# Two scatters a step in the first attention, each with a wait of its own, in place of three behind one wait

### What is the reference?

```python
x = x + _L0_xattn_ref(_layernorm(x), ctx_768, mask, Wq, Wkv)
x = x + _L0_ffn_ref(_layernorm(x), router_w, router_b, w1, b1, w2, b2)
x = x + _L1_xattn_ref(_layernorm(x), ctx_768, w_q, w_k, w_v, w_out, b_out)
x = x + _L1_ffn_ref(_layernorm(x), w_router, gate_up_proj, down_proj, ...)
# in _L0_ffn_ref:
topk_p, topk_i = jax.lax.top_k(softmax(xf @ router_w + router_b), 2)
rank = jnp.arange(A) - starts[se]
slot = jnp.where(rank < cap, se * cap + rank, E * cap)
buf = jnp.zeros((E * cap + 1, d)).at[slot].set(xf[st])
```

### What does the change do?

```diff
     for b in STEPS:
         for r in rounds_at("rank", b - 1):
             queue += [(r, n, k) for n in round_batches(r) for k in range(2)]
-        some = 3 if b <= NB else len(queue)
+        some = 2 if b <= NB else len(queue)
         plan[b], queue = queue[:some], queue[some:]
@@ GpSimd, front()
-                        if plan[b] and within_batches(b - 1):
+                        if plan[b] and b >= NB - 2 and within_batches(b - 1):
                             pool.wait_ge(o_full, O_USE["pv", b - 1] + 1)
-                        for item in plan[b]:
+                        for k, item in enumerate(plan[b]):
+                            if b < NB - 2 and k == 0 and b % QH != 2:
+                                pool.wait_ge(mf_full, 2 * (b + 2) + 1)
+                            elif b < NB - 2:
+                                pool.wait_ge(cf_done, b + 2)
                             scatter_front(*item)
```

### Where does the old version spend its time?

How to read it: one execution, slowest core, us unless ns; L and a number is a source line. 1 busy time by engine, 2 the same in 40 slices (tenths; PEclk the granted TensorE clock), 3 DMA queues, 4 the chain that set the end, 5 groups by cost and what they waited for, 6 DMA issues and landing times.

```text
span 945.9 us, 30877 instructions
## 1 busy us (share of the span) xinstructions
PE 863.0 (91%) x12294; PEld 726.9 (77%) x12294; DVE 569.9 (60%) x1613; ACT 535.7 (57%) x1132; POOL 449.2 (47%) x544
## 2 busy tenths in 40 slices
PE   7998888988999979999999999999999997898783
PEld 3565555553699958999999999999999987878783
DVE  5788776653023356777777777777777665434442
ACT  2787776541366546666666666666676641226551
POOL 7123443357104044565666556665754344544453
PEclk7999999775999989999999999999999999899998
DMA  5333332101466316531111011101100002253330
GB/s 147 105 113 113 118 106 66 66 32 42 128 194 167 100 33 196 187 132 44 28 30 31 17 30 30 26 21 30 31 21 14 11 3 63 96 162 108 98 96 7
DMA packets 75215, 71.98 MB, mean 76 GB/s; under 512 B 13409, under 2 KB 66984, under 8 KB 74306
## 3 DMA queue, kind: packets, MB, share of 16 engines
q1 hardware_dynamic: 67138, 55.05, 19.8%
q0 software_dynamic: 7136, 14.71, 5.0%
q10 hardware_dynamic: 800, 0.24, 0.1%
HBM read 37.72 MB, written 30.49 MB: 72 GB/s over the span
## 4 chain that ended last, share of the span: by engine, by line
PE 74%; issue 9%; DVE 7%; POOL 4%; ACT 3%; DMA 2%; another core or an unknown queue 1%; SPq 0%; POOLq 0%; ACTq 0%; DVEq 0%
PE of L1105 8%; PE sf L1069 7%; PE jf L1002 6%; PE sf L1054 5%; PE sf L1314 4%; PE mf L1033 4%; PE sf L1270 4%; PE sf L1280 4%; PE jf L1011 3%; PE sf L1011 3%; PE sf L848 2%; PE of L894 2%; PE mf L1092 2%; PE sf L1075 2%; PE jf L1006 1%
## 5 line engine op out<-in xcount | busy, mean ns | idle before, releaser
L717 POOL TENSOR_TENSOR pl<-pT,ph 128x512 bf16<-128x512 f32 x128 | 146.1, 1165 | 126.6 <-DVE ph L1768 126.0
L1774 DVE TENSOR_REDUCE cmxb<-mf 128x8 bf16<-128x1024 f32 x64 | 78.3, 1224 | 53.2 <-PE mf L1092 53.2
L663 POOL DMA_INDIRECT buf<-gu,slots x64 | 63.5, 992 | 88.7 <-PE of L894 71.6
L1616 DVE TENSOR_REDUCE cmx<-mf 128x8 bf16<-128x1024 f32 x64 | 78.3, 1224 | 41.0 <-PE mf L875 32.6
L1460 ACT ACTIVATE pT<-sf 128x1024 f32<-128x1024 f32 x64 | 66.9, 1045 | 25.3 <-PE sf L1075 25.3
L1378 ACT ACTIVATE pTf<-sf 128x1024 f32<-128x1024 f32 x64 | 62.5, 1021 | 28.7 <-PE sf L855 17.1
L1069 PE MATMUL sf<-qTs,kTs 64*128 64x128 f32 x1024 | 75.3, 287 | 0.0
L706 POOL DMA_INDIRECT gb<-eo,slots x56 | 56.6, 1011 | 27.3 <-DMA eo<-rows 14.4
L793 POOL DMA_INDIRECT out<-rows x47 | 45.7, 973 | 47.5 <-DVE rows L2064 37.5
L1069 PEld LDWEIGHTS sf<-qTs,kTs 64*128 64x128 f32 x1024 | 62.9, 189 | 5.7 <-issue 0.2
L1002 PE MATMUL jf<-wo,oT 128*128 128x128 f32 x480 | 60.8, 280 | 0.0
(11 more groups left out here) (282 smaller groups left out, 2671.1 us busy)
## 6 DMA issues: line engine op xcount, KB each, us to landing
buf<-zero SPq DMA_DIRECT2D x12, 516.0 KB, 6.8
ctxT<-in_ctxP SPq DMA_DIRECT2D x32, 192.0 KB, 2.5
rows<-buf SPq DMA_DIRECT2D x47, 129.0 KB
buf<-zero SPq DMA_DIRECT2D x20, 256.0 KB, 3.7
rows<-buf SPq DMA_DIRECT2D x40, 128.0 KB
eo<-rows SPq DMA_DIRECT2D x40, 128.0 KB
gu<-in_gu SPq DMA_DIRECT2D x4, 1024.0 KB
rows<-in_x SPq DMA_DIRECT2D x8, 256.0 KB, 4.9
```

The lines of the kernel that those rows point to most:

```text
L663: nc.gpsimd.indirect_dma_start(out=buf0[:, :], out_offset=bass.IndirectOffsetOnAxis(ap=slots0[:, k, b:b + 1], axis=0), in_=xna0[:, b, :], ...
L717: nc.gpsimd.tensor_tensor(pl[h][:, :, c, :], pT[h][:, :, c, :], ph[h][:, :, c, :], ALU.subtract)\
L1616: nc.vector.reduce_max(to, mf[:, :, :].rearrange("p c (j k) -> p c j k", j=QH), AX.X)\
L1774: nc.vector.reduce_max(cmx1[b % 2][:, :].rearrange("p (r k) -> p r k", r=2)[:, :, 4 * h:4 * h + 4], M1p[:, :, :].rearrange("p r (c k) -> p ...
```

### How fast was the old version?

| | |
|---|---|
| median of 3 runs | 944.05 us |
| profiled execution | 947.74 us, span 945.9 us |
| mean granted TensorE clock | 0.948 of full speed |
| PE (TensorE) busy | 863.0 us, 91% |
| DVE (VectorE) busy | 569.9 us, 60% |
| ACT (ScalarE) busy | 535.7 us, 57% |
| POOL (GpSimd) busy | 449.2 us, 47% |
| scatters of the first attention (L663) | 64, 63.5 us, 992 ns each |
| GpSimd idle just before them | 88.7 us, of which 71.6 behind the weighted values (L894) |

### Did it help?

Faster: a run takes 0.55% less time than it did.

The change makes the kernel faster: 943.75 us median of 42 runs (937.43 to 947.89), beside 948.84 us for the kernel before on the same chips (42 runs, 943.51 to 958.42). The ratio is 0.9945, with a 95% interval of 0.9929 to 0.9961, so about 5.2 us. The forecast was 3.6 us the other way. The 943.75 us lie inside the range that was given in microseconds only because the kernel before took 948.84 us in these runs and not the 944.05 us that the range was worked out from.

A forecast was written before the change was run, and what follows sets the result against it. The prediction took TensorE, ScalarE and VectorE to bound the loop, and ScalarE's wait for GpSimd's roots the stage's end. 5.1 us lost less 1.5 gained made 3.6 us more, 947.7 us, between 943.2 and 950.5.

The forecast's parts named there:

- a loss at the end of the first attention: After the last weighted values: four more scatters on GpSimd push back roots, last routing and next stage, 4 x 1.28 = 5.1 us.
- a small gain in its loop: Loop of the first attention: spreading the scatters gives about 0.3 us a group, some 1.5 us over five groups.
- no engine of the loop waits for the scatters: Loop of the first attention: GpSimd mostly idle, so moving scatters alone moves nothing on the other engines' path, apart from contention.
- the routing work: Loop, groups of four batches: routing starting with the scatters makes most of the 4.1 us growth, 19.9 to 24.0 us.
- The way to the other side: Loop: spreading three scatters in a row gives back 1.8 us in each of four groups, ending at 942.0 us; faster: 0.12.
- TensorE's clock: From 162 us on: the lowered clock could begin or end elsewhere, widening the range on both sides; no size given.

### Why was the prediction wrong?

The prediction took two steps, a loss at the end of the first attention and a small gain in its loop, and gave 5.1 - 1.5 = 3.6 us slower. Measured is 5.2 us faster.

The loss at the end was right. At two a step the queue leaves eight scatters between the last weighted values and the roots of the last group instead of four, at 1.28 us each. From the weighted values to the last scatter the traces show 33.8 us after and 28.7 us before, 5.1 us. Where the change was given three scatters a step again in its last five steps, it was 28.3 us, and the ratio to before was 0.9898 in place of 0.9945.

The step that failed was the gain in the loop, the term of 1.5 us. The prediction said that no engine of the loop waits for the scatters, put most of the 4.1 us by which a group of four batches grows once scatters begin down to the routing work that begins with them, and gave the spreading 1.5 us in all. The loop gained 9.1 us in the two traces. That is six times the term. With all scatters before step 30 left out a group fell from 23.8 to 20.7 us, so the scatters cost 3.0 us of it.

The main cause of the outcome is that scatters issued closely after each other delay the increments by which TensorE tells the other engines that its work is done. Before, three scatters in a row came with a pause in which ScalarE and VectorE did not start on scores that TensorE had ended: in one step 2.45 and 1.94 us, for ScalarE 12.6 us in seven waits between 80 and 162 us. After the change these waits came to 9.2 us, and TensorE's latest increment came 1.9 us after its instruction in place of 2.6. With the scatters of the loop left out, no increment was more than 0.10 us late, ScalarE waited 0.5 us for scores, and the kernel took 0.9854 of its time before: so it is the scatters. That it is how closely they follow each other, three more kernels show. Two scatters a step in one pair, with the old wait kept, gave 0.9918, so the gain doesn't need the new waits. Three a step with a wait in between gave 0.9859, so it doesn't need fewer scatters a step. Three in a row begun at the coarse scores, where six fall within 9 us, gave 1.0143 with waits of up to 3.8 us; in that kernel TensorE's granted clock also fell after the pauses. By what path scatters delay TensorE's increments stays open.

The way to the other side that the prediction named, that three scatters in a row cost the loop its time and spreading them gives back 7.2 us, is what happened, with 9.1 us. Its 1.8 us a group was the right size: for the third and fourth interval between roots the two traces show 47.5 and 44.0 us, 1.75 us each. It could have been weighed higher: the timeline of the kernel before already showed ScalarE and VectorE starting within 0.2 us of each other after a wait that it puts down to "remote", on a core that works with no other, and each time after a third scatter. The prediction looked for an engine that waits for GpSimd by a semaphore and found none. It did not ask why engines waited on for scores that had long ended.

TensorE's clock plays a small part. It was granted in full (2.4 GHz) from 29.0 to 162.1 us before and from 28.7 to 172.1 us after; then came the first stretch at 1.2 GHz, and the last groups of the loop run at it in part in both. Of the 9.1 us, 6.0 were gained before the root of the fifth group (75.19 to 144.79 us before, 73.37 to 136.93 us after), at the full clock in both traces. How the other 3.1 us divide between the clock and the pauses was not measured.

### What carries over to other kernels?

Indirect DMAs from GpSimd aren't free for the rest of the core because nothing waits for them: in this kernel it paid to let no more than two follow directly, by a wait or other work between them. Look in the timeline for several engines that start again at the same moment, long after the instruction that they waited for has ended. When a queue is emptied more slowly, count what it leaves for the end; here that cost 5.1 of 9.1 us, and three a step, spread, had both. When the time of a loop grows as two kinds of work start together, measure with one of them left out before putting the growth down to the other.

### What did the runs show of the hardware?

- A scatter of 128 rows takes GpSimd 0.97 us whether a row has 512 or 64 bytes, and follows the one before at a pitch of 1.28 us.
- Beside scatters TensorE's increments of semaphores come late, and only TensorE's: from 80 to 162 us up to 2.6 us with three in a row, 3.2 us where six fall within 9 us, 1.3 us with pairs, and 0.10 us without scatters. The recorded increments of ScalarE, VectorE and GpSimd come within 0.02 us in all eight kernels.
- Pairs aren't wholly free: with two a step a group still took 0.8 to 1.3 us more than without scatters.
- The DMA issues of SyncE give no sign of being held up by scatters. Four of them took 3.41 us beside a third scatter before, but four also took up to 3.58 us with the scatters of the loop left out.
- What path it is that they share stays open. The Trainium skill, "DMA: Bandwidth & Descriptors", section "SWDGE vs HWDGE vs iDMA", says that a DMA issued from GpSimd has its descriptors computed in software there and written to rings, and that those of SyncE are made by hardware and are immune to VectorE's locking GpSimd out. It tells of GpSimd as the one that waits. Here it is the other way round: GpSimd's scatters keep their 0.97 us, and the engines that need TensorE's increments wait. That the pause stays with an eighth of the bytes agrees with a cost of descriptors rather than of data, but no run here shows the rings themselves.
